# Moving two small vector jobs between VectorE and GpSimd, with a new order of the work, in a decoder layer

### Which function is being tuned?

```python
# x: (2, 512, 128), ctx: (2, 154, 128); 16 heads of 8
x = layernorm(x + self_attention(x))        # two-step projections with rope, causal
x = layernorm(x + cross_attention(x, ctx))  # 154 keys, rope, biases
# mixture of experts: E = 8, 256 hidden units, the best 2 of 8 for each token
probs = softmax(x @ wg.T)
topk_w, topk_idx = top_k(probs, 2)
topk_w = topk_w / sum(topk_w)
expert_w = sum(one_hot(topk_idx, E) * topk_w[..., None], axis=1)
h1 = einsum('th,eih->tei', x, w1)
h3 = einsum('th,eih->tei', x, w3)
y = einsum('tei,ehi->teh', silu(h1) * h3, w2)
out = layernorm(x + einsum('te,teh->th', expert_w, y))
```

### Which lines change?

The low parts of the experts' weights (WS) are made by DVE, not POOL. The parts of the maxima (MP) of units 8 to 11, the first batch's cross attention, are made by POOL, not DVE; units 0 to 7 have POOL and units 12 to 15 DVE as before. The DVE's MP waits for the one before it. The scheduler's table of tasks follows, with a duration of 0.62 for WS on DVE, and the table `EARLY` has other entries, so the orders of all engines can differ. The diff, with the table cut:

```diff
--- before.py
+++ after.py
@@ -71,6 +71,11 @@
 
 def unit_of(st, b, g):
     return (st * B + b) * NG + g
+
+
+def parts_by_pool(u):
+
+    return u < B * NG + NG
 
 
 def a_fills(u):
@@ -240,7 +245,7 @@
                 deps.append((("B", (u - AHEAD, 0)), 0))
             late = [(1, ("MP", (u - 2,)))] if k == 0 and u >= 2 else []
             add("A", (u, k), [("PE", sum(mm(n * width(i)) for i, _, n, _ in parts)), ("DVE", red)], deps, late)
-        add("MP", (u,), [("POOL", 0.55) if st == 0 else ("DVE", 0.4)], [("A", (u, len(fills) - 1))] + ([(("MT", (u - 2,)), 0)] if u >= 2 else []))
+        add("MP", (u,), [("POOL", 0.55) if parts_by_pool(u) else ("DVE", 0.4)], [("A", (u, len(fills) - 1))] + ([(("MT", (u - 2,)), 0), ("MP", (u - 1,))] if u >= 2 else []))
         add("MT", (u,), [("PE", 0.67), ("ACT", 0.5)], [("MP", (u,))],
             [(1, (("B", (u - 2, len(b_fills(u - 2)) - 1)), 0))] if u >= 2 else [])
         for k, blocks in enumerate(b_fills(u)):
@@ -295,7 +300,7 @@
 
     for c in range(2 * WC):
         add("WD", (c,), [("SP", 0.6)], [("WS", (c - 2,))] if c >= 2 else [("U", (1, "v"))], after=3.5)
-        add("WS", (c,), [("ACT", 0.54), ("POOL", 1.23)],
+        add("WS", (c,), [("ACT", 0.54), ("DVE", 0.62)],
             [("WD", (c,))] + ([(("B", (B * NG - 1, len(b_fills(0)) - 1)), 0)] if c == 0 else []))
     add("W2", (), [("SP", 0.6)], [last_pv(NG - 1)], after=7.0)
 
@@ -416,16 +421,17 @@
 SLOTS = 4
 
 EARLY = {
-    ('A', 13): -16, ('A', 2): 19, ('A', 6): 17, ('A', 8): -4, ('B', 0): 67, ('B', 1): 143, ('B', 11): 92, ('B', 13): 23,
...
+    ('A', 11): 2, ('A', 13): 11, ('A', 14): -6, ('A', 7): -28, ('A', 8): 284, ('B', 1): 194, ('B', 13): 61, ('B', 6): 38,
...
 }
 
 
@@ -892,12 +898,6 @@
                         diag = half[:, u % 2, :].rearrange("p (j c) -> p j c", j=2)[:, :, base:base + 128]
                         nc.gpsimd.affine_select(out=diag, in_=diag, pattern=[[0, 2], [1, 128]], compare_op=ALU.is_ge, fill=0.0,
                                                 base=0, channel_multiplier=-1).then_inc(s_mk, 1)
-                elif kind == "WS":
-                    c, = args
-                    cols = slice(c % WC * (FT * 128 // WC), (c % WC + 1) * (FT * 128 // WC))
-                    pool.wait_ge(s_wh, c + 1)
-                    nc.gpsimd.tensor_tensor(wp[:, c // WC, 1, cols], stage[:, c % 2, :], wp[:, c // WC, 0, cols].bitcast(FP32),
-                                            ALU.subtract).then_inc(s_wl, 1)
                 elif kind == "SX":
                     k, i = args
                     if k == i == 0:
@@ -1506,11 +1506,18 @@
                     u, = args
                     p = u % 2
                     fill_done(dve, "A", [("A", (u, k)) for k in range(len(a_fills(u)))])
+                    dve.wait_ge(s_mp, u)
                     job_filled(dve, ("MT", (u - 2,)))
                     rows = mpad[:, p, :, :].rearrange("q i (j c) -> q i j c", c=32)
                     link(nc.vector.tensor_copy(rows[:, :, :, ROWS], negm[:, p, :, :]))
                     nc.vector.tensor_tensor(rows[:, :, :, ROWS + 1], negm[:, p, :, :], rows[:, :, :, ROWS].bitcast(FP32),
                                             ALU.subtract).then_inc(s_mp, 1)
+                elif kind == "WS":
+                    c, = args
+                    cols = slice(c % WC * (FT * 128 // WC), (c % WC + 1) * (FT * 128 // WC))
+                    dve.wait_ge(s_wh, c + 1)
+                    nc.vector.tensor_tensor(wp[:, c // WC, 1, cols], stage[:, c % 2, :], wp[:, c // WC, 0, cols].bitcast(FP32),
+                                            ALU.subtract).then_inc(s_wl, 1)
                 elif kind == "VH":
                     b, = args
                     ps = bank(JOB[item])
```

### Where does the old version spend its time?

One profiled execution on the slowest core, in us unless ns is written; L12 is line 12 of the kernel. 1 busy time (PEld: TensorE's weight loads), 2 busy tenths in 40 slices (PEclk: granted clock), 3 DMA queues, 4 the chain that ended last, 5 costly groups with the idle time before them and its releaser, 6 DMA issues.

```text
span 251.0 us, 4691 instructions
## 1 busy us (share of the span) xinstructions
PE 234.1 (93%) x1443; PEld 164.2 (65%) x1443; DVE 186.1 (74%) x631; ACT 161.2 (64%) x332; POOL 97.3 (39%) x161
## 2 busy tenths in 40 slices
PE   7999999999999999999898999887899999998981
PEld 3456668666666766677565577453489878886970
DVE  6557786988989999698975598980399763339964
ACT  2698585797979778897787735645458665212234
POOL 9996548133241454425444631173011000660200
PEclk9999999999999999999999999999999999999999
DMA  6980002000005000000202200012211111110101
GB/s 238 341 310 3 1 1 84 3 1 1 3 0 170 0 1 4 0 3 0 84 18 69 85 0 3 0 54 85 74 33 42 44 42 34 33 52 3 43 0 42
DMA packets 10568, 12.57 MB, mean 50 GB/s; under 512 B 1200, under 2 KB 7728, under 8 KB 10416
## 3 DMA queue, kind: packets, MB, share of 16 engines
q1 hardware_dynamic: 9456, 10.43, 12.7%
q0 software_dynamic: 512, 1.05, 1.4%
q10 hardware_dynamic: 576, 0.79, 0.9%
HBM read 9.25 MB, written 3.01 MB: 49 GB/s over the span
## 4 chain that ended last, share of the span: by engine, by line
PE 72%; DVE 15%; ACT 5%; issue 5%; DMA 1%; POOL 1%; another core or an unknown queue 0%; DVEq 0%; ACTq 0%
PE psA L1054 11%; PE psB L1083 9%; PE psO L1106 8%; PE psJ L1186 4%; PE psJ L952 3%; PE psA L1249 2%; ACT prob L1348 2%; PE psJ L1067 2%; PE psJ L953 2%; DVE junk L1569 2%; PE psJ L990 2%; PE psO L1111 2%; PE psO L982 2%; PE psJ L1065 2%; DVE negm L1574 1%
## 5 line engine op out<-in xcount | busy, mean ns | idle before, releaser
L1569 DVE CUSTOM_DVE_ANT_0 junk<-psA,c 128x128 bf16<-128x128 f32 (+3 forms) x128 | 55.8, 486 | 8.9 <-PE psA L1054 8.4
L1348 ACT ACTIVATE prob<-psB 128x512 f32<-128x512 f32 (+1 forms) x88 | 47.3, 560 | 11.5 <-PE psB L1083 10.3
L1083 PE MATMUL psB<-qb,kst 128*128 128x512 f32 (+3 forms) x128 | 39.6, 350 | 0.2 <-ACT prob L1348 0.2
L1054 PE MATMUL psA<-kst,qa 128*128 128x512 f32 (+1 forms) x88 | 35.1, 410 | 0.2
L1083 PEld LDWEIGHTS psB<-qb,kst 128*128 128x128 f32 x128 | 22.7, 188 | 13.4 <-issue 5.2
L1574 DVE TENSOR_REDUCE negm<-psA 128x3 f32<-128x462 f32 (+1 forms) x48 | 26.2, 578 | 6.7 <-PE psA L1054 6.3
L1348 ACT ACTIVATE prob_more<-psB 128x512 f32<-128x512 f32 (+1 forms) x48 | 24.2, 528 | 10.0 <-PE psB L1083 9.4
L893 POOL TENSOR_SCALAR_AFFINE_SELECT prob<-prob 128x256 f32<-128x256 f32 x32 | 13.1, 410 | 33.7 <-ACT prob_more L1348 33.5
L1392 ACT ACTIVATE silu<-psA 128x512 f32<-128x512 f32 x16 | 9.6, 598 | 24.9 <-DVE hid L1732 16.9
L1054 PEld LDWEIGHTS psA<-kst,qa 128*128 128x128 f32 x88 | 16.6, 189 | 6.0 <-issue 2.6
L1106 PE MATMUL psO<-prob_more,v 128*32 128x512 f32 (+3 forms) x128 | 20.3, 438 | 0.0
(11 more groups left out here) (198 smaller groups left out, 570.0 us busy)
## 6 DMA issues: line engine op xcount, KB each, us to landing
c<-w_dram SPq DMA_DIRECT2D x8, 256.0 KB, 2.6
w<-w_dram SPq DMA_DIRECT2D x1, 1024.0 KB, 4.8
xs_dram<-kst SPq DMA_DIRECT2D x1, 960.0 KB, 7.4
ys_dram<-ys SPq DMA_DIRECT2D x7, 128.0 KB, 1.8
rest<-xs_dram SPq DMA_DIRECT2D x3, 256.0 KB, 2.7
c<-c_dram SPq DMA_DIRECT2D x1, 666.0 KB, 8.3
xT<-xt_dram SPq DMA_DIRECT2D x2, 256.0 KB, 4.6
x_tok<-x_dram SPq DMA_DIRECT2D x1, 512.0 KB, 9.4
```

The source lines that it names most:

```text
L1054: last = nc.tensor.matmul(ps[:, c:c + heads * width].rearrange("p (n w) -> p n w", n=heads), qa[:, u % SLOTS, 128 * i:128 * i + 128], keys ...
L1083: last = nc.tensor.matmul(ps[:, c:c + S - 128 * kt], keys, qb[:, u % 2, 128 * kt:S], start=m == 0, stop=m == len(blocks) - 1, skip_group_c ...
L1348: nc.scalar.activation(dst, psB[n % SIZE["B"]][:, 0:cols], ACT.Exp, scale=SCALE).then_inc(b_done[n % SIZE["B"]], 1)
L1569: last = nc.vector.tensor_tensor_reduce(out=junk[:, p, cols], in0=psA[p][:, cols], in1=c32[:, C_MASK + S - width:C_MASK + S], scale=-1.0, ...
```

### How long did it take before?

| | |
|---|---|
| time, median of 3 runs | 250.74 us (249.97 to 250.84) |
| the profiled execution's own time | 252.74 us |
| its span | 251.0 us |
| PE busy | 234.1 us (93%) |
| DVE busy | 186.1 us (74%) |
| ACT busy | 161.2 us (64%) |
| POOL busy | 97.3 us (39%) |
| chain that ended last | PE 72%, DVE 15%, ACT 5%, issue 5%, POOL 1% |

### What did the forecast say?

The prediction took TensorE to bound the kernel where the change acts, and summed 250.7 - 0.8 (shorter layernorm chain) - 0.3 (new table) = 249.6 us, with a range of 247.2 to 252.0 us.

### What happened to the run time?

New time over old: 0.9921, so faster.

The kernel after takes 248.39 us (median of 4 runs, 248.07 to 248.65) against 250.47 us of the kernel before (4 runs): a ratio of 0.9921, 95% interval 0.9904 to 0.9937, 2.1 us or 0.8% faster. The forecast was 249.6 us, with faster by over 0.5% as its likeliest class.

What follows compares the result with a forecast made beforehand.

Steps and rivals of the forecast that it cites:

- TensorE bounds the kernel, and only its idle time can be given back: TensorE, 126 to 142 and 160 to 178 us: moved work can give back only its idle 1.03 + 3.04 = 4.07 us.
- 0.8 us to the moves: TensorE, 126 to 142 us: of the layernorm chain's 2.25 us at most 1.03 can come back; 0.8 us counted.
- 0.3 us to the new table: TensorE, 160 to 178 us: the new table reorders everything; 0.3 us of the 3.04 us idle counted for it.
- GpSimd's subtractions stretched VectorE's neighbours: VectorE beside GpSimd's low parts: maxima copy 1.23 us against 0.18, x_tok scaling 1.55 against 0.60; at least 2.0 us saved.
- The first lies outside the stretch from 126 us on: TensorE from 126 to 142 us: busy 14.97 of 16 us, so at most 1.03 us can come back there.
- the 2.25 us by which the layernorm's chain was to be shorter: Layernorm chain without GpSimd's subtractions: 1.30 us for one ahead of mv and rstd, plus 0.95 us of stretched x_tok scaling.
- VectorE some 3 us busier: VectorE: eight subtractions added, four pairs of maxima parts shed (1.4 us); ends about 3 us busier, where it has slack.
- the estimated 6.4: VectorE: eight subtractions of 128x512 at an estimated 0.8 us each, 6.4 us.
- the two that the forecast counted: VectorE's stretched maxima copy and x_tok scaling: 1.05 + 0.95 = 2.0 us saved at least.
- The hole of 3.04 us from 160 to 178 us: TensorE, busy 14.96 of 18 us there: 3.04 us idle, of which 0.3 us was counted as coming back.

### Why the time and its class came out, and the attribution did not

**The main cause is the new order of work, not the two moves.** With every engine in its new order, but the low parts back on GpSimd and the maxima's splits back on VectorE, the kernel took 247.81 us, against 250.40 of the kernel before in the same series (ratio 0.9892, 0.9872 to 0.9913). With both moves in the old orders it took 250.89 us (1.0016, 1.0003 to 1.0028). The measured change, moves and orders, is 0.9921. The medians in us:

| | old orders | new orders |
|---|---|---|
| neither move | 250.40 | 247.81 |
| low parts on VectorE alone | 249.61 | 248.55 |
| maxima's splits on GpSimd alone | not run | 247.77 |
| both | 250.89 | 248.39 |

The runs come from three series; the kernel before had medians of 250.40 to 250.47 in them. In the new orders the moves bring nothing. That they cost something (0.6 us by the medians) is not shown: the intervals of the ratios overlap or, for the maxima's splits alone (0.9883, 0.9863 to 0.9904), meet. A moved item stood where the schedule had planned its start; what the moves would bring at other places was not run.

**TensorE bounds the kernel, and only its idle time can be given back: held in the main.** Its idle time fell from 16.9 to 13.7 us over the two traces, about half of that by chance (0.84 and 0.76 us, below). Its busy time fell too, from 234.1 to 232.7 us, for which the forecast had no term: 0.6 us are the fillers (47 in 7.7 us before, 42 in 7.1 after), and 0.7 us are slower experts' matmuls in the one trace of before (64.40 us busy in the last stretch, 63.70 with both moves in the old orders).

**The failed step is the attribution: 0.8 us to the moves and 0.3 us to the new table.** The new orders carry 2.6 us and need neither move. The forecast priced what the diff names and treated the table as noise of 0.3 us, since its effect couldn't be read from a list of corrections. The total, 249.6 us, missed 248.39 by 1.2 us, and the class, faster by over 0.5%, was met by luck: the reason given for it brought nothing in these orders.

**GpSimd's subtractions stretched VectorE's neighbours: held, and both ways remove it.** In the kernel before, the copy of the maxima began on VectorE at 119.96 us and ended at 121.19; GpSimd's subtraction, begun at 119.87, took 1.29 us and ended at 121.16. The second half of the split, which the forecast did not count, went the same way beside the next subtraction, which ended at 122.39:

```profile
121.23 1.20 DVE L1512 TENSOR_TENSOR mpad<-negm,mpad 128x16 fp32r<-128x16 f32 x1
```

A sum into z, with one of its two inputs in PSUM, ran inside a later subtraction in its usual 0.42 us. By the Trainium skill, SBUF — State Buffer, section Who interferes with whom, VectorE's second pair of SBUF ports is GpSimd's, and where an instruction of VectorE needs that pair, whoever issues first holds it for the whole instruction. The trace agrees: the small copy, issued 0.09 us after the large subtraction, ended 0.03 us after it. The holes that this made on TensorE were 0.97 us at 122.5 us, ahead of a maxima fold, and 0.65 us at 133.0, ahead of a transpose. The first lies outside the stretch from 126 us on that the forecast looked at. The second is less than the 2.25 us by which the layernorm's chain was to be shorter; of the 1.30 us in that sum only 1.0 was a delay, as the mean and variance that GpSimd needed were ready at 129.21 and it turned to them at 130.22. Both holes vanish when the subtractions alone go to VectorE. They also vanish when they stay on GpSimd in the new orders, where the splits run between two subtractions in 0.18 and 0.19 us, and TensorE has no idle time at all from 116 to 134 us. Two remedies for one hole don't add up.

**0.8 us back from the moves: the size was right, by luck, for one of them, in an order that the change doesn't have.** With the low parts alone moved and the old orders kept, the kernel took 249.61 us, ratio 0.9964 (0.9949 to 0.9978): the 1.62 us of holes went, and 0.93 us came back as waits for VectorE at 141 and 146 us. The forecast had 0.8 us as a part of the idle time from 126 to 142 us, with neither of the two terms that make it up here. Moving the maxima's splits too took it all away (250.89 us): there they queue on GpSimd behind 1.60 us of copies of cross keys, TensorE stands 0.79 us at the fold behind them and 0.17 us at a later one, and the waits at 141 and 146 us stay. These holes add up to 2.19 us, where the kernel before has 0.97 + 0.65 + 0.30 = 1.92. The forecast had no price for that queue.

**VectorE some 3 us busier: missed.** It is 186.0 us busy after 186.1. The eight low parts cost 5.5 us, not the estimated 6.4; the splits and copies of the maxima on VectorE fell from 5.3 to 1.7 us, the scalings of x_tok from 7.2 to 6.1, the low parts of the queries from 3.1 to 2.8. The stretched instructions had cost more than the two that the forecast counted.

**The hole of 3.04 us from 160 to 178 us: partly chance.** One wait in it was 1.29 us in the kernel before's trace:

```profile
174.19 0.99 PE L1083 MATMUL psB<-qb,kc 128*128 128x512 f32 x2 [1.29 <-ACT prob L1348]
```

With both moves in the old orders, the same matmul waited 0.45 us:

```profile
174.34 0.50 PE L1102 MATMUL psB<-qb,kc 128*128 128x512 f32 x1 [0.45 <-ACT prob L1367]
```

In the four other traces in the old orders (with both moves, with the low parts alone moved, with the third head group's cross keys earlier, and with these last two together) TensorE was busy for 16.89 or 16.90 of 20 us from 160 to 180, where the trace of before had 16.05. From the last eviction of psO (below) to the end that trace took 72.98 us, and 71.52 with the old orders and both moves: 1.46 us more, in the experts' matmuls, of which 0.76 is idle time of TensorE. Together 0.84 + 1.46 are the 2.3 us by which that execution was over its median. What made them late in this one execution stays open. A gain of 4.6 us read from the two spans would be double the real one.

**Where in the orders the gain lies** can be told by stretch, not by decision. The eviction of psO, the products of the exponentials with the values, after each pair of units marks progress. In the kernel before and with the new orders alone, the first, third and last of eight:

```profile
56.56 0.61 ACT L1354 ACTIVATE po_sb<-psO 128x512 f32<-128x512 f32 x1
...
100.92 0.59 ACT L1354 ACTIVATE po_sb<-psO 128x512 f32<-128x512 f32 x1
...
178.02 0.60 ACT L1354 ACTIVATE po_sb<-psO 128x512 f32<-128x512 f32 x1 [1.51 <-PE psO L1111]
```

```profile
56.20 0.60 ACT L1379 ACTIVATE po_sb<-psO 128x512 f32<-128x512 f32 x1
...
99.02 0.58 ACT L1379 ACTIVATE po_sb<-psO 128x512 f32<-128x512 f32 x1
...
173.98 0.60 ACT L1379 ACTIVATE po_sb<-psO 128x512 f32<-128x512 f32 x1 [1.72 <-PE psO L1136]
```

From the first to the last it is 121.46 us before and 117.78 with the new orders: 3.68 us less, of which 1.29 - 0.45 = 0.84 is the chance wait. All of the gain lies in the attention; from there to the end it is 72.98 and 72.02 us, and 72.98 - 1.46 = 71.52 without the other chance delay, so the new orders are 0.5 us slower there.

By the third eviction the new orders are already 44.36 - 42.82 = 1.54 us ahead. None of the work that the change moves has run by then: the first of the four splits begins at 112.4 us before and at 109.9 with the new orders, the first low part at 119.9 and 119.0. No move can have made this part. Some of it is work put off, as TensorE runs 302 matmuls between these two marks in place of 310. From the third eviction to the last it is 77.10 - 0.84 = 76.26 us before and 74.96 with the new orders alone, and 74.97 with the low parts alone moved in the old orders: there the two remedies are worth the same, and they don't add up (74.93 in the kernel after).

The single decision tried, whether the third head group's cross keys come ahead of the first cross queries or between the first cross maxima, was worth nothing in the old orders (0.9993, 0.9979 to 1.0006) and some 0.7 us in the new ones. Which other decisions make up the rest stays open.

### What carries over to other kernels?

When a diff moves work and also changes the order of everything, hold each engine's order fixed and make the moves alone, and then the orders alone, before any of it is credited. A hole can have two independent remedies, and the second then brings nothing; a move that closes a hole can open another in the destination's queue, so look at what stands ahead of the moved work there. Compare the profiled execution's own time with the median first: a trace that is 2 us slow shows holes that its kernel usually doesn't have.

### What did the runs show of the hardware?

- A small instruction can last as long as what is left of the other engine's large one: on VectorE a copy of 128x16 took 1.23 us beside a GpSimd subtraction of 128x512, and 0.18 us alone. It also works the other way: in the old orders with both moves, a subtraction of 128x16 on GpSimd took 0.54 us beside a low part on VectorE and 0.23 us otherwise.
- The same subtraction of 128x512 takes 0.69 us on VectorE and 1.28 us on GpSimd.
